# Routed experts in 39 blocks of 256 slots, two raw weight buffers, first weight parts made by VectorE

## What was changed

A block has 256 slots in place of 512, and 39 blocks replace 23. The groups of the shared expert stay at 512 tokens. Each raw weight matrix has two buffers, the second in a part of `xn`, so a load waits for the subtraction of two blocks before. The first parts are made by VectorE, in its order behind the splits of `h`; GpSimd keeps the subtractions. A block's down products now lie in one PSUM tile and are taken out by one ScalarE instruction. The split parts keep one buffer each. The routing's arrays grow with the number of blocks.

```diff
-BLOCK = 512
-BLOCKS = 23
+BLOCK = 256
+BLOCKS = 39
...
-        many = s.sb("many", [P, E, E])
+        FILLS = T * P // BLOCK
+        many = s.sb("many", [P, E, FILLS])
...
-    TT = BLOCK // P
+    TT, BT = 4, BLOCK // P
...
+        raw_ups, raw_dns = ([raw[:, :], xn[:, at:at + TT, :].rearrange("p t d -> p (t d)")]
+                            for raw, at in ((raw_up, 2 * TT), (raw_dn, 3 * TT)))
...
-                if j:
-                    sp.wait_ge(up_split, j)
-                sp.dma_start(raw_up[:, :], up_dram[bass.ds(e, 1), :, :].rearrange("e p n -> (e p) n")).then_inc(up_in, 16)
+                if j >= 2:
+                    sp.wait_ge(up_split, j - 1)
+                sp.dma_start(raw_ups[j % 2], up_dram[bass.ds(e, 1), :, :].rearrange("e p n -> (e p) n")).then_inc(up_in[j % 2], 16)
...
             for j in range(BLOCKS):
-                n = G + j
-                pool.wait_ge(up_in, 16 * (j + 1))
-                pool.wait_ge(hp_ready, n * FT)
-                pool.tensor_copy(up1[:, :], raw_up[:, :]).then_inc(up1_done, 1)
                 pool.wait_ge(up1_done, j + 1)
-                pool.tensor_tensor(up2[:, :], raw_up[:, :], up1[:, :].bitcast(F32), ALU.subtract).then_inc(up_split, 1)
-                pool.wait_ge(dn_in, 16 * (j + 1))
-                pool.wait_ge(yp_ready, n * 2)
-                pool.tensor_copy(dn1[:, :], raw_dn[:, :]).then_inc(dn1_done, 1)
+                pool.tensor_tensor(up2[:, :], raw_ups[j % 2], up1[:, :].bitcast(F32), ALU.subtract).then_inc(up_split, 1)
                 pool.wait_ge(dn1_done, j + 1)
-                pool.tensor_tensor(dn2[:, :], raw_dn[:, :], dn1[:, :].bitcast(F32), ALU.subtract).then_inc(dn_split, 1)
+                pool.tensor_tensor(dn2[:, :], raw_dns[j % 2], dn1[:, :].bitcast(F32), ALU.subtract).then_inc(dn_split, 1)
...
+            def block_downs(j):
+                bank = yp[j % 2]
+                pe.wait_ge(y_taken, G * 2 + j - 1)
+                for f in range(FT):
+                    pe.wait_ge(h_split, (G + j) * FT + f + 1)
+                    down(0, f, bank)
+                for f in range(FT):
+                    mm = down(1, f, bank)
+                mm.then_inc(yp_ready, 1)
...
-                ups(G + j, ((up1, v1), (up1, v2), (up2, v1)), False)
+                ups(G + j, ((up1, v1), (up1, v2), (up2, v1)), False, NB)
                 if j + 1 < BLOCKS:
                     transposes(j + 1, 1 - k)
                 pe.wait_ge(dn_split, j + 1)
-                downs(G + j, False)
+                block_downs(j)
...
-                for u in range(2):
-                    act.wait_ge(yp_ready, (G + j) * 2 + u + 1)
-                    if j >= 2 and u == 0:
-                        act.wait_ge(stored[k], 16 * (j // 2))
-                    act.activation(y_out[k][:, 2 * u:2 * u + 2, :], yp[u][:, :, :], ACT.Copy).then_inc(y_taken, 1)
+                act.wait_ge(yp_ready, G * 2 + j + 1)
+                if j >= 2:
+                    act.wait_ge(stored[k], 16 * (j // 2))
+                act.activation(y_out[k], yp[k][:, :, :], ACT.Copy).then_inc(y_taken, 1)
...
+            def up_first(j):
+
+                dve.wait_ge(up_in[j % 2], 16 * (j // 2 + 1))
+                dve.wait_ge(hp_ready, (G + j) * FT)
+                dve.tensor_copy(up1[:, :], raw_ups[j % 2]).then_inc(up1_done, 1)
+
+            def dn_first(j):
+
+                dve.wait_ge(dn_in[j % 2], 16 * (j // 2 + 1))
+                dve.wait_ge(yp_ready, G * 2 + j)
+                dve.tensor_copy(dn1[:, :], raw_dns[j % 2]).then_inc(dn1_done, 1)
...
+            up_first(0)
             turned_rest(0, 0)
+            dn_first(0)
             for j in range(BLOCKS):
-                splits(G + j)
+                splits(G + j, NB)
                 if j + 1 < BLOCKS:
+                    up_first(j + 1)
                     turned_rest(j + 1, 1 - j % 2)
+                    dn_first(j + 1)
```

## The program it belongs to

```python
logits = xt @ router_w.T + router_b
probs = softmax(logits)
top_vals, top_idx = top_k(probs, 2)
top_vals = top_vals / sum(top_vals)
combine = sum(one_hot(top_idx, 8) * top_vals[..., None], axis=1)
h = einsum('td,efd->tef', xt, w_up)
y = einsum('tef,edf->ted', silu(h), w_down)
out = einsum('ted,te->td', y, combine)
hs = einsum('td,sfd->tsf', xt, shared_w_up)
out = out + einsum('tsf,sdf->td', silu(hs), shared_w_down)
x = x + 0.5 * out
```

## The kernel as it stood

| | |
|---|---|
| time, median of 3 runs | 3956.42 us (3927.99 to 3970.81) |
| the profiled execution's own time | 3962.68 us |
| its span in the trace | 3960.9 us |
| TensorE (PE) busy | 3366.9 us, 85% |
| VectorE (DVE) busy | 2450.6 us, 62% |
| ScalarE (ACT) busy | 1988.3 us, 50% |
| GpSimd (POOL) busy | 1030.6 us, 26% |
| mean granted TensorE clock | 0.905 |
| between 350 and 450 us (routed blocks): PE, DVE, ACT, POOL busy | 100.00, 41.18, 54.65, 60.56 us; clock 1.00 |

### Its profile

How to read it: one execution, slowest core, us unless ns; L and a number is a source line. 1 busy time by engine, 2 the same in 40 slices (tenths; PEclk the granted TensorE clock), 3 DMA queues, 4 the chain that set the end, 5 groups by cost and what they waited for, 6 DMA issues and landing times. The chain is left out here.

```text
span 3960.9 us, 72433 instructions
## 1 busy us (share of the span) xinstructions
PE 3366.9 (85%) x26777; PEld 2121.4 (54%) x26777; DVE 2450.6 (62%) x3404; ACT 1988.3 (50%) x3906; POOL 1030.6 (26%) x840
## 2 busy tenths in 40 slices
PE   5999639996899908867399999999999999999786
PEld 3899539995889806744133333333333333334575
DVE  6343343335434346873378786878786887882688
ACT  2455312222345405522067676767676776776453
POOL 2665631111656574621000000000000000000364
PEclk8999869998999958989589898999998998999798
DMA  5355320000255430004300202020102010000000
GB/s 193 126 172 172 125 61 0 0 0 12 86 176 176 143 102 0 0 29 163 53 1 2 33 2 33 2 34 2 34 2 33 2 29 7 2 2 4 22 21 21
DMA packets 103367, 205.88 MB, mean 52 GB/s; under 512 B 11440, under 2 KB 68656, under 8 KB 101040
## 3 DMA queue, kind: packets, MB, share of 16 engines
q1 hardware_dynamic: 90800, 168.53, 14.8%
q0 software_dynamic: 12288, 33.57, 2.6%
HBM read 127.61 MB, written 73.92 MB: 51 GB/s over the span
## 5 line engine op out<-in xcount | busy, mean ns | idle before, releaser
L1711 DVE TENSOR_REDUCE soft4h_top<-soft4h_ap 128x2 f32<-128x1024 f32 (+3 forms) x1152 | 1288.8, 1135 | 360.0 <-PE soft4h_ap L1553 221.9
L1669 ACT ACTIVATE soft4h_p<-soft4h_st 128x512 f32<-128x512 f32 (+3 forms) x2304 | 1169.0, 560 | 449.6 <-PE soft4h_st L1597 291.4
L1621 PE MATMUL soft4h_op<-soft4h_p,soft4h_vh 128*17 128x256 f32 (+1 forms) x8704 | 740.8, 395 | 12.3 <-issue 10.0
L1597 PE MATMUL soft4h_st<-soft4h_qs,soft4h_ks 50*128 50x512 f32 (+3 forms) x2304 | 575.8, 496 | 16.8 <-ACT soft4h_p L1669 6.1
L1553 PE MATMUL soft4h_ap<-soft4h_ks,soft4h_qs 48*128 48x512 f32 (+3 forms) x2304 | 492.9, 430 | 91.4 <-DMA soft4h_ks<-soft_qk_parts 54.0
L1597 PEld LDWEIGHTS soft4h_st<-soft4h_qs,soft4h_ks 50*128 50x128 f32 x2304 | 222.6, 190 | 540.5 <-ACT soft4h_p L1669 508.3
L633 DVE TENSOR_TENSOR experts_h<-experts_h 128x512 fp32r<-128x512 f32 x248 | 211.5, 866 | 400.8 <-ACT experts_h L607 400.8
L554 PE MATMUL experts_yp<-moe_first,experts_h 128*128 128x256 f32 x1984 | 364.6, 282 | 0.0
L1621 PEld LDWEIGHTS soft4h_op<-soft4h_p,soft4h_vh 128*17 128x17 f32 x8704 | 153.4, 96 | 331.4 <-ACT soft4h_p L1669 165.5
L771 POOL TENSOR_TENSOR spikes_h<-spikes_h 128x512 fp32r<-128x512 f32 x128 | 267.2, 2114 | 218.3 <-ACT spikes_h L753 218.3
L1553 PEld LDWEIGHTS soft4h_ap<-soft4h_ks,soft4h_qs 48*128 48x128 f32 x2304 | 234.8, 200 | 144.5 <-DVE soft4h_top L1711 73.3
(11 more groups left out here) (235 smaller groups left out, 4945.4 us busy)
## 6 DMA issues: line engine op xcount, KB each, us to landing
moe_raw<-in_up SPq DMA_DIRECT2D x48, 512.0 KB, 3.6
moe_raw<-in_dn SPq DMA_DIRECT2D x48, 512.0 KB, 3.6
experts_xr<-slots_x SPq DMA_DIRECT2D x46, 512.0 KB, 4.7
slots_y<-moe_xn SPq DMA_DIRECT2D x46, 512.0 KB
soft_qk_parts<-soft4p_parts SPq DMA_DIRECT2D x32, 512.0 KB, 2.7
soft4h_qs<-soft_qk_parts SPq DMA_DIRECT2D x48, 256.0 KB
slots_x<-route_blank SPq DMA_DIRECT2D x23, 512.0 KB, 14.2
soft4h_ks<-soft_qk_parts SPq DMA_DIRECT2D x16, 512.0 KB
```

The lines of the kernel that those rows point to most:

```text
L1597: mm = pe.matmul(bank[h][:, lo:N], ks[k][b:b + KS, kt * P:(kt + 1) * P], qs[k][b:b + KS, g * N + lo:(g + 1) * N], start=True, stop=not dia ...
L1621: mm = pe.matmul(op[strip:strip + M, lo:HN], vh[k][:, kt, h, :], p[i % P_RING][:, h, qh * HN + lo:(qh + 1) * HN], start=(kt == 0), stop=(i ...
L1669: act.activation(p[i % P_RING][:, h, lo:N], st[(2 * i + h) % ST_RING][:, lo:N], ACT.Exp, scale=SCALE).then_inc(m["exp_done"], 1)
L1711: dve.reduce_max(top[g % 2][:, :, t % TG, c:c + 1], ap[slot][:, :, 0:width], AX_X).then_inc(m["a_free"], 1)
```

## Timing with the edit

Run time went up by 0.9%.

The changed kernel takes 3992.65 us (median of 20 runs, 3960.13 to 4017.75) against 3964.79 us (20 runs, 3927.99 to 4009.77) for the kernel before: a ratio of 1.009, 95% interval 1.0055 to 1.0124. It is slower, by about 0.9%, less than half of what was forecast. The profiled execution has a span of 4013.3 us.

What follows compares the result with a forecast made beforehand. The making of split weights with one buffer pair was to bound routed blocks at 8.2 us: 39 x 8.2 = 320 us against 279, 41 more per stage, 82 in both, so 4038 us, range 3985 to 4100.

Steps and rivals of the forecast that it cites:

- TensorE's gain: Routed blocks of 256 slots: 6.2 us of TensorE each; were TensorE still the limit, 37 us less per stage.
- The cause of the loss: Routed blocks: one pair of split buffers, so making the weights outlasts TensorE's work; cycle 8.2 us, TensorE idling some 2.
- Two terms of the sum: In the 8.2 us block cycle: VectorE's first-part copy of 1024 elements, 1.2 us, and GpSimd's subtraction, 2.73 us.
- the other terms: Rest of the 8.2 us block cycle: two Silus 0.7, last split 0.45, up matmuls 2.85, handoffs 0.3 us.
- Its way to the other side: Routed blocks: copy 0.6 us, subtraction 2.35, so a period under 7.1 us and a kernel near 3945 us.
- VectorE's down cast might stretch GpSimd's up subtraction: Routed blocks: VectorE's copy for the down weights, running beside GpSimd's 2.73 us subtraction, perhaps stretches it; no size given.
- as was predicted of the buffers: Routed blocks' weight loads: the double raw buffers hide loads that were not waited for; no time given.

Runs made afterwards that it cites:

- The second comparison: The changed kernel, nothing edited, run again against the kernel before: 3982.43 us (8 runs) against 3966.49, ratio 1.004.

## Review

### Why the prediction was wrong in size

The prediction was slower by 82 us, from a routed block (256 slots) of 8.2 us, where one of 512 slots had taken 12.12 us. The kernel was slower by 0.9% (ratio 1.009, interval 1.0055 to 1.0124), from a block of 7.40 us. The profiles put 17 and 21 us of it in the two expert stages.

- **TensorE's gain: right.** A 256-slot block was priced at 6.2 us of TensorE. With a second pair of up parts and nearly all of the down weights' second part left out it was 6.13 us, without a gap, and the kernel took 3878.45 us against 3958.99: a gain of 80 us is there in the smaller blocks, and the change gives it all back.
- **The cause of the loss: right.** The single pair of split up parts was named, with its chain from the last up matmul over Silu, split, cast and subtraction to the next block's first. With 2.2 us of GpSimd's other work left out of every block the period stayed at 7.40 us (3992.98 us); the chain alone is enough to hold it there. 39 x 7.40 = 289 us against 23 x 12.12 = 279 is 10 us a stage, and the profiles show 7 to 11.
- **Two terms of the sum: too large, and this is the step that failed.** The up cast was put at 1.2 us, by stretching a VectorE copy of 256 elements that took 425 ns. That copy reads PSUM, the matmuls' output memory; the cast goes from SBUF to SBUF and took 0.69 us. The Trainium skill, page "VectorE: DVE Perf Modes", section "Mode 2×_2P — use both read ports for one tensor", says that a copy with both sides in SBUF can move two elements per cycle and one from PSUM cannot; the trace agrees, with 0.69 us for 1024 elements beside 425 ns for 256. GpSimd's subtraction was put at 2.73 us, as in the kernel before, perhaps more. There it began while VectorE's 0.73 us split was running (391.23 us, the split until 391.69), and ended 2.27 us after the split; in the changed kernel the up cast comes first and only an operation with one input in PSUM runs beside the subtraction, and it took 2.37 us. The two are 0.87 us of 8.2; the other terms together were right to 0.1. 39 blocks x 2 stages x 0.8 us = 62 of the 82 us.
- **Its way to the other side.** The prediction also weighed a cast of 0.6 us and a subtraction of 2.35, close to what they turned out to be, and gave for them a period under 7.1 us and 3945 us. Its own terms add up to 0.7 + 0.45 + 0.6 + 2.35 + 2.85 + 0.3 = 7.25 us, which is some 3964 us and no gain.
- **That VectorE's down cast might stretch GpSimd's up subtraction: the wrong way round.** The subtraction, which starts first, keeps its 2.37 us, and the cast waits inside its own 1.27 us.
- **What the prediction did not see: a second limit of nearly the same height.** It treated the chain as the only limit. With a second pair of up parts, made a block ahead, the period fell only from 7.40 to 7.28 us (3966.59 us, ratio to the kernel before 1.0031): GpSimd's two subtractions, VectorE's two casts and four splits then follow each other without a gap. The Trainium skill, page "SBUF — State Buffer", section "Who interferes with whom", gives the rule: VectorE and GpSimd share one pair of ports, and whichever of a two-port copy or an operation with two SBUF inputs on VectorE and an operation on GpSimd that reads SBUF comes second waits for the whole of the first. The rows here agree: a down cast that starts inside GpSimd's subtraction ends 0.54 us after it, and a split 0.28 us after it. Whoever had cured the chain alone would have gained some 10 us by the periods (39 x 2 x 0.12; the profiles show 8 to 11), not the 100 that 39 x 2 x 1.27 us promise.
- **The move of the casts to VectorE.** With 512-slot blocks the casts' move and the second raw buffers together cost and gained nothing that shows (3957.33 us against 3958.99), as was predicted of the buffers. With 256-slot blocks it is what makes the change bearable: with the casts left on GpSimd the kernel took 4302.49 us against 3966.49.

The main cause of the outcome: halving the blocks halves TensorE's work per block (12.12 to 6.13 us), but not the making of the weight parts, which is per block and, with one pair of up parts, cannot begin before the last up matmul of the block before. It had been hidden; now the chain from up matmuls over Silu, split, cast and subtraction to the next up matmuls sets the period at 7.40 us, 1.27 us above TensorE's own, 39 times in each of two stages. That is 99 us of waiting, against some 80 us that the fewer slots save.

The ratio 1.009 is 36 us and the medians differ by 28, but the expert stages show 17 to 21. The second comparison gave 1.004 (0.9992 to 1.0089), which is 16 us. At equal granted clock the executions of the two kernels lie 14 to 18 us apart, and in the two profiles whose spans differ by 52 us the other 34 lie in stages with the same code at a lower clock (0.95 and 0.92 in linear attention). So the change itself costs some 14 to 21 us, and the rest goes with the clock. What stays open is whether the change has a part in the clock of the later stages; no run settles it.

### What to carry to other kernels

When blocks are made smaller, list the work that is per block and not per row, and write its whole cycle down, from the release of each single buffer back to the same release; where it exceeds the shorter block, the gain is gone. Then sum, apart from that, what VectorE (two inputs in SBUF, or a copy from SBUF to SBUF) and GpSimd do in a block as if they were one engine. Two limits of nearly the same height each look like none when removed alone (7.28 and 7.40 us here), and only the kernel with both removed shows the gain (6.13). And take a duration from a row with the same memories on both sides and the same neighbour, since 256 elements from PSUM and an operation that had waited for another engine both misled here.

### What the runs showed of the hardware

- A float32 to float32r cast of 128 x 1024 from SBUF to SBUF takes 0.69 us on VectorE and 1.04 on GpSimd; when it starts inside a GpSimd subtraction, VectorE's takes 1.27 to 1.31 in the changed kernel, of which 0.54 lie behind the subtraction's end. The wait is inside the instruction's duration, not in the idle time before it.
- Where GpSimd had several instructions ready in a row (casts left on GpSimd), VectorE's splits got in about one between two of them: four of 0.42 us took 6.48 us.
- In that kernel, whose TensorE had gaps of up to 1.87 us inside the down matmuls, the granted clock was 0.79 in 250 to 350 us, so part of the time at the lower of the two levels (1.2 GHz). Three matmuls of 256 columns came in 0.64 us there (317.80 to 318.44) and in 0.36 at the full clock. In the changed kernel, with one gap of about 0.97 us in each 7.40, the clock stayed at 1.00.
- The same softmax attention took 1904 us in the profile where its mean granted clock was 0.92 (the blocks of 512 kept) and 1947 us in the one where it was 0.90 (the changed kernel).
